# Normalised rows in front of the last projection: from VectorE to ScalarE, their offset from GpSimd

**Profiler page.** How to read it: one execution, slowest core, us unless ns; L and a number is a source line. 1 busy time by engine, 2 the same in 40 slices (tenths; PEclk the granted TensorE clock), 3 DMA queues, 4 the chain that set the end, 5 groups by cost and what they waited for, 6 DMA issues and landing times. The chain is left out here.

```text
span 1728.3 us, 40362 instructions
## 1 busy us (share of the span) xinstructions
PE 1431.3 (83%) x12368; PEld 928.8 (54%) x12385; DVE 1112.0 (64%) x2886; ACT 711.9 (41%) x1429; POOL 542.6 (31%) x653
## 2 busy tenths in 40 slices
PE   2788898888898888888888872999999999967775
PEld 1244444444444444444444432878888888855554
DVE  4576767767767767776666324666665555548887
ACT  1355445544454455454444222434344344412333
POOL 4221333322333233322331112454543000036662
PEclk9699889998989999999888755999999999978887
DMA  2200100100010001000000005333332111123332
GB/s 76 85 11 22 38 26 13 36 31 24 18 36 30 24 18 36 30 24 18 30 16 4 13 13 166 110 92 103 94 105 67 48 43 45 40 66 105 115 104 66
DMA packets 64492, 88.40 MB, mean 51 GB/s; under 512 B 7587, under 2 KB 52019, under 8 KB 64438
## 3 DMA queue, kind: packets, MB, share of 16 engines
q1 hardware_dynamic: 42566, 44.95, 8.5%
q0 software_dynamic: 10176, 31.47, 6.1%
q10 hardware_dynamic: 11696, 11.27, 1.9%
HBM read 56.70 MB, written 30.97 MB: 51 GB/s over the span
## 5 line engine op out<-in xcount | busy, mean ns | idle before, releaser
L443 ACT ACTIVATE prob<-s 128x512 f32<-128x512 f32 (+1 forms) x512 | 273.1, 543 | 342.8 <-PE s L864 201.2
L569 DVE TENSOR_REDUCE negm_x<-s 128x2 f32<-128x512 f32 x256 | 171.4, 684 | 95.2 <-PE s L834 94.0
L1369 DVE CAST hid_h<-hf 128x256 bf16<-128x256 f32 x312 | 99.1, 318 | 158.7 <-ACT hf L1304 156.5
L569 DVE TENSOR_REDUCE negm_c<-s 128x2 f32<-128x256 f32 (+1 forms) x256 | 137.8, 549 | 76.4 <-PE s L836 74.2
L1426 PE MATMUL hb<-nx_h,w_h 128*128 128x256 bf16 x624 | 171.4, 275 | 12.4 <-ACT hf L1304 9.3
L1304 ACT ACTIVATE hf<-hb,b 128x256 f32<-128x256 f32 x312 | 135.4, 474 | 101.3 <-PE hb L1426 81.8
L1441 PE MATMUL yb<-w_h,hid_h 128*128 x624 | 170.0, 272 | 5.6 <-DVE hid_l L1372 4.9
L1426 PE MATMUL hb<-nx_l,w_h 128*128 128x256 bf16 x624 | 171.1, 274 | 0.0
L1426 PE MATMUL hb<-nx_h,w_l 128*128 128x256 bf16 x624 | 171.0, 274 | 0.0
L1441 PE MATMUL yb<-w_h,hid_l 128*128 x624 | 170.1, 273 | 0.0
L1441 PE MATMUL yb<-w_l,hid_h 128*128 x624 | 170.0, 272 | 0.0
(11 more groups left out here) (291 smaller groups left out, 3003.5 us busy)
## 6 DMA issues: line engine op xcount, KB each, us to landing
wf<-in_fc POOLq DMA_DIRECT2D x28, 512.0 KB, 4.2
xt<-xs SPq DMA_DIRECT2D x39, 256.0 KB, 2.7
ys<-yt ACTq DMA_DIRECT2D x39, 256.0 KB, 2.1
ctxb<-in_ctx SPq DMA_DIRECT2D x16, 512.0 KB, 3.7
res<-in_x SPq DMA_DIRECT2D x16, 256.0 KB, 2.7
u_d<-uo SPq DMA_DIRECT2D x16, 256.0 KB, 2.3
u<-u_d SPq DMA_DIRECT2D x16, 256.0 KB, 2.8
out<-out_t SPq DMA_DIRECT2D x16, 256.0 KB, 2.5
```

The costliest lines, as they stand in the source:

```text
L443: act.activation(prob[:, n % NPT, :, lo:S], s2[n % 2][:, :, lo:S], ACT.Exp).then_inc(p_full, 1)
L569: v.tensor_reduce(negm[k][:, qq, h0:h0 + 3:2], s1[n % 2][:, :, 0:keys], AX.X, ALU.max, negate=True).then_inc(s1_free, 1)
L1369: v.tensor_copy(hid[0][:, f, :], hf[:, f % NH, :]).then_inc(s_hi, 1)
```

**Old kernel.**

| what | value |
|---|---|
| median of 3 runs | 1733.75 us (1731.26 to 1738.88) |
| profiled execution, its own time | 1729.99 us |
| span of its trace | 1728.3 us |
| mean granted TensorE clock | 0.898 |
| busy: PE / DVE / ACT / POOL | 1431.3 / 1112.0 / 711.9 / 542.6 us |
| last phase, about 1604.0 to 1614.7 us, one turn: DVE / PE / POOL / ACT busy | 8.97 / 8.53 / 7.10 / 3.27 us |

**Task.**

```python
x = x + _L0_xattn_ref(ctx_2048, _layernorm(x, axis=-1), L0_xattn_b, itok)
x = x + _L0_ffn_ref(_layernorm(x, axis=-1), ...)          # attention + top-2 of 8 experts
x = x + _L1_xattn_ref(_layernorm(x, axis=-1), ctx_2048, mask, W_in, b_in, g_res, g_init)
x = x + _L1_ffn_ref(_layernorm(x, axis=-1), kernel, input_scale, kernel_scale, bias)

# inside _L1_xattn_ref
h = rmsnorm(embeds, g_res)                    # embeds = layernorm(x)
h = jnp.einsum('bld,ed->ble', h, W_in) + b_in
...
return depool_out + h                          # depool_out: gathered rows of a running decay
```

**Change tried.** In the last phase VectorE's two operations that made `xh` as (x - mean) x factor are taken out. GpSimd makes `negmean` = -mean and, after the factor, `shift` = -mean x factor, and ScalarE makes `xh` as factor x row + shift, two activations at the head of its turn. The waits on `xh` (TensorE's transposes, GpSimd's next factor, VectorE's next mean) follow it to ScalarE.

```diff
--- before.py
+++ after.py
@@ -1463,6 +1463,7 @@
         take = sb("take", [P, QT, S])
         mt = sb("mt", [P, QT, S])
         sth, mvh, rh = sb("sth", [P, QT, 6]), sb("mvh", [P, QT, 2]), sb("rh", [P, 2, QT])
+        negmean, shift = sb("negmean", [P, QT]), sb("shift_c", [P, QT])
         xh, nt = sb("xh_c", [P, QT, D]), sb("nt", [P, KD, S])
         x3 = sb("x3", [P, 2, QT, D])
         stq, mvq, rq = sb("stq", [P, QT, 6]), sb("mvq", [P, QT, 2]), sb("rq", [P, 2, QT])
@@ -1480,11 +1481,12 @@
         AA = Steps(sem("a_act"), "mt")
         AE = Steps(sem("a_pe"), "mt")
         SD = Steps(sem("s_dve"), "sum1 sum2 stats aggr")
-        HD = Steps(sem("h_dve"), "xh x3")
+        HD = Steps(sem("h_dve"), "x3")
+        HX = Steps(sem("h_act_rows"), "xh")
         HA = Steps(sem("h_act"), "nt")
         GP = Steps(sem("g_pool"), "where")
         s_yg = [sem(f"rows_gathered{k}") for k in range(TOPK)]
-        HP = Steps(sem("s_pool"), "vv r12")
+        HP = Steps(sem("s_pool"), "vv negmean r12 shift")
         HE = Steps(sem("h_pe"), "t h")
         QD = Steps(sem("q_dve"), "stats aggr xb exp big sum q")
         QP = Steps(sem("q_pool"), "veps rstd")
@@ -1555,9 +1557,12 @@
 
                     passed(pool, SD, "aggr", t, 0)
                     pool.tensor_scalar(rh[:, 0, :], mvh[:, :, 1], 1.0 + EPS, EPS * EPS, ALU.mult, ALU.add).then_inc(HP.sem, 1)
+                    pool.tensor_scalar(negmean[:], mvh[:, :, 0], -1.0, None, ALU.mult).then_inc(HP.sem, 1)
                     passed(pool, HP, "vv", t, 0)
-                    passed(pool, HD, "xh", t, 1)
+                    passed(pool, HX, "xh", t, 1)
                     pool.tensor_tensor(rh[:, 1, :], rh[:, 0, :], halfneg[:], ALU.pow).then_inc(HP.sem, 1)
+                    passed(pool, HP, "r12", t, 0)
+                    pool.tensor_tensor(shift[:], negmean[:], rh[:, 1, :], ALU.mult).then_inc(HP.sem, 1)
                 if t.on(-1):
                     gather(t, -1, 1)
 
@@ -1567,7 +1572,12 @@
         def _(act):
             def turn(t):
                 if t.on(1):
-
+                    passed(act, HP, "shift", t, 1)
+                    passed(act, HE, "t", t, 1, 1)
+                    for tt in range(QT):
+                        last = act.activation(xh[:, tt, :].unsqueeze(1), res[:, bass.ds(t.b(1) * QT + tt, 1), :], ACT.Identity,
+                                              scale=rh[:, 1, tt:tt + 1], bias=shift[:, tt:tt + 1])
+                    last.then_inc(HX.sem, 1)
                     passed(act, HE, "t", t, 1)
                     pt = p_t[:].rearrange("p (k s) -> p k s", k=KD)
                     passed(act, HE, "h", t, 1, 1)
@@ -1597,13 +1607,6 @@
 
             def turn(t):
                 a, h, q = t.on(0), t.on(1), t.on(2)
-                if h:
-                    tok = [res[:, bass.ds(t.b(1) * QT + tt, 1), :] for tt in range(QT)]
-                    passed(v, HP, "r12", t, 1)
-                    passed(v, HE, "t", t, 1, 1)
-                    for tt in range(QT):
-                        last = v.tensor_scalar(xh[:, tt, :].unsqueeze(1), tok[tt], mvh[:, tt, 0:1], rh[:, 1, tt:tt + 1], ALU.subtract, ALU.mult)
-                    last.then_inc(HD.sem, 1)
                 if q:
                     x3q = x3[:, parity(t.b(2))]
                     passed(v, HD, "x3", t, 2)
@@ -1656,7 +1659,7 @@
                     last.then_inc(QD.sem, 1)
                 if a:
                     passed(v, SD, "stats", t, 0)
-                    passed(v, HD, "xh", t, 1)
+                    passed(v, HX, "xh", t, 1)
                     for tt in range(QT):
                         last = v.bn_aggr(mvh[:, tt, :], sth[:, tt, :])
                     last.then_inc(SD.sem, 1)
@@ -1689,7 +1692,7 @@
             def turn(t):
                 a, h, q = t.on(0), t.on(1), t.on(2)
                 if h:
-                    passed(pe, HD, "xh", t, 1)
+                    passed(pe, HX, "xh", t, 1)
                     passed(pe, HA, "nt", t, 1, 1)
                     for k in range(KD):
                         for tt in range(QT):
```

**Estimate beforehand.** The prediction took the loop through TensorE and ScalarE, about 11.8 us a turn against GpSimd's 11.3, as the bound: 1.1 us for some 13 turns, 14 us, plus 1.7 us at the drain, about 16 us, so 1750 us, range 1741 to 1760.

**Effect.** The edit cost 2.2% of the run time.

The changed kernel takes 1773.18 us (median of 6 runs, 1764.57 to 1782.93) against 1734.24 us for the kernel before (6 runs, 1729.24 to 1738.88). The ratio is 1.0217, with a 95% interval of 1.0188 to 1.0246: slower by 38.9 us. The profiled execution took 1775.37 us, with a span of 1773.6 us.

What follows compares the result with a forecast made beforehand.

Steps and rivals of the forecast that it cites:

- VectorE's freed time brings nothing: Last phase: VectorE's making of `xh` is outside the chain of waits, so removing it frees nothing the end waits for.
- GpSimd's loop grows by an estimated 0.65 us a turn: Gathers and row factor on GpSimd, VectorE's adding: `negmean` and `shift` add 0.65 us, about 10 us over 15 turns.
- TensorE's transposes wait for `y` and then `xh`: ScalarE makes `xh` after the previous `y`, two activations about 0.84 us; transposes and what follows on TensorE start 1.7 us later.
- the loop through TensorE and ScalarE is about 11.8 us: Last phase, per turn: 10.65 + 1.7 - 0.59 us of slack waiting for `qq`, over the 11.3 of GpSimd's loop.
- The end of the pipeline, put at 1.7 us: Where the pipeline drains, the later start of the transposes counts once more, 1.7 us.
- About 16 us in all: Whole kernel: 1.1 us for some 13 full turns, 14 us, plus 1.7 us once at the drain; 1750 us.
- The way to no slower: Rival: VectorE limits the turn; its freed 0.8 us pays for GpSimd's additions, near 1732 us; within 0.5% 0.13, faster 0.04.

**Why the prediction missed, though its mechanism was there.**

The main cause of the measured 38.9 us: ScalarE makes `xh` only behind the previous `y`, and TensorE idles 1.94 us a turn for it. That makes the loop through TensorE and ScalarE the longest, and in this loop most of the projection `p_h` runs at TensorE's lower clock in every turn. From its start to that of `p_mt` it takes 6.43 us, in a phase with a granted clock of 0.76; before it took 4.98 us in the mean (clock 0.84), and it takes 3.67 us when TensorE is kept busy (clock 1.00). The loop is 13.65 us long where the turn was 10.65 us. Over the 15 turns from the first row factor to the last this made 33.1 us, and the end of the pipeline behind them took 5.7 us longer. With `xh` on ScalarE, the offset made by VectorE and TensorE kept busy with idle matmuls, the kernel took 1736.4 us, not distinguishable from before (ratio 1.0016, 0.9991 to 1.0041); without the idle matmuls the same kernel took 1770.3 us.

Point by point:

- *VectorE's freed time brings nothing, since its making of `xh` is not in the chain.* Borne out. VectorE had 9.1 us less work over the program (1112.0 to 1102.9 us busy), and no run with `xh` on ScalarE was faster than the kernel before.
- *GpSimd's loop grows by an estimated 0.65 us a turn, by itself to about 1745 us.* The term was mis-sized, the time nearly right. With only the two additions put into the kernel before, the turn grew by 1.0 us to 11.64 and the kernel took 1744.0 us, 13.2 us more than the kernel before in the same comparison (1730.8 us). That the time came so near the forecast is partly luck: the kernel before was some 3.5 us faster in that comparison than the 1734.24 us above. The stretch from the first factor operation to the second gathers grew by 1.3 us: 0.1 ahead of the power operation, 0.5 in that operation as recorded, 0.4 for `shift` with its wait, and 0.3 more between the last operation and the gather; 0.3 us came back in a shorter first gather. In the changed kernel this loop does not count: with the additions taken out again the kernel still took 1770.3 us.
- *TensorE's transposes wait for `y` and then `xh`, and start 1.7 us later.* Right in kind, and 1.94 us in size: the two activations took 1.08 us, not the 0.84 that was taken over from `nt`. With `xh` moved ahead of `y` in ScalarE's order and nothing else changed, the wait fell to 0.37 us and the kernel took 1750.7 us.
- *TensorE's 0.59 us of slack taken off, the loop through TensorE and ScalarE is about 11.8 us.* This is the step that failed. It took the rest of the loop over at its old length, with nothing for the clock. Two stretches grew: `p_h` by 1.45 us, its groups of four matmuls now at 1.71 us in three of four cases, and the stretch from the transposes `p_q` to `p_y` by 0.34 us, because ScalarE's copy `mt` now runs right before `qt` instead of during TensorE's wait for `qq`. With 0.24 us for the longer `xh`, these make 2.0 us; 0.16 us was saved from `p_mt` to `p_q`, 0.06 us lost from `p_t` to `p_h`, and 11.8 became 13.65. By this count some 1.5 us of the 3.0 us a turn are the slower `p_h`, and 1.5 us the order on ScalarE; the first was left out of the sum, the second was in it with 1.1 us. The end of the pipeline, put at 1.7 us, took 5.7 us longer. The trace of before had the warning in it: the granted clock was 0.84 between 1600 and 1700 us, and the four matmuls of a `p_h` group took 1.92 us at the start of a turn's `p_h` and 1.03 later in it.
- *About 16 us in all, 1750 us, 1741 to 1760.* Measured were 38.9 us and 1773.18 us, outside the range. 1750 us is close to what the kernel takes with `xh` ahead of `y` (1750.7 us) and with the idle matmuls (1747.4 us), but that is luck: in both it is GpSimd's loop that bounds the turn, not the one that the sum named.
- *The way to no slower, through VectorE's freed time.* It did not happen: VectorE stood idle 37 of 100 us in the phase afterwards (62.65 us busy).

On the clock, the Trainium skill, "TensorE: Matmul & The Clock Gate", Part 1, says that TensorE runs at one of two levels, 1.2 or 2.4 GHz, and falls to the lower when it has been idle. These traces agree: the same four matmuls of `p_h` take 1.71 us in the chain or 0.86, a factor of two, 0.76 as the mean of the phase is a mixture of the two levels, and it is 1.00 where idle matmuls fill TensorE's waits. The same part of the Trainium skill puts the cost of the ramp up to full clock at under 1% of a typical kernel's span. Here the loss was more: 1770.3 us without the idle matmuls is 2.0% above 1736.4 us with them, for otherwise the same work, and `p_h` was slow in each turn.

Not settled: which of TensorE's waits brings the lower clock. The idle matmuls filled two of them, for `xh` and, right ahead of `p_h`, for `nt` (1.24 us). The wait for `xh` is not the only cause: with `xh` moved ahead of `y` it was 0.37 us and the granted clock still 0.78, with `p_h` at 5.1 to 6.5 us; with GpSimd's two additions alone and no wait for `xh` the clock was 0.78 too. There GpSimd's loop was the longer one and a slow `p_h` cost little.

Not settled either: why GpSimd's power operation shows 1.25 us when `negmean` stands ahead of it and 0.72 us when it does not. It shows 0.73 and 0.70 us in the first two and the last of its 16 operations in the changed kernel, with `negmean` ahead of it too, so part of it may be a wait for the operation before that the record counts as busy; no run took this apart.

**What to carry to other kernels.**

When work moves to another engine, put its place in that engine's program order into the loop, and look for every loop that the new order closes, not only for the engine that bounded the kernel before. A new wait on TensorE can cost more than its own length: once TensorE is in the longest loop, what its matmuls lose in clock counts too. If the profile shows a granted clock under 1 there, size both, by the durations of the same matmuls at either level. Two loops of nearly the same length hide each other: to size one, the other must be made short in the same run.

**What the runs showed of the hardware.**

- Fourteen idle matmuls a turn, 1.85 us of TensorE's time in each (1.14 and 0.71 us) and all within its waits, raised the granted clock of the phase from 0.76 to 1.00 and made the kernel 22 to 26 us faster.
- An activation of 128x256 with a factor and an offset per row took 588 ns in the mean (`xh`), one with a factor alone 471 ns (`nt`), so 117 ns more. The source (SBUF or PSUM) and the function differ too, and no run separates them. The Trainium skill, "ScalarE: Activation LUTs", section "ACT is a hardware spline evaluator", under "What ACT_TABLE_LOAD costs", gives about 93 ns for each operand that is a pointer to one value per partition; the measured difference is of that size and somewhat larger.
- On GpSimd the two added operations on 128x2 values took 0.42 us (`negmean`) and 0.20 us (`shift`), 0.6 us together, but they lengthened the stretch up to the gathers by 1.3 us.
